# Stacking the half tile of layers 1 and 2, with new orders, in a DLRM interaction kernel

**Profile.** The page is one execution under the profiler, slowest core; times in us unless marked ns, Lnnn a source line. Parts: engine busy times, 40 slices in busy tenths (PEclk is TensorE's granted clock), DMA queues, the critical chain, the costliest instruction groups (busy, mean ns, idle before and its releaser), DMA issues.

```text
span 2473.3 us, 32883 instructions
## 1 busy us (share of the span) xinstructions
PE 2387.6 (97%) x8972; PEld 1625.0 (66%) x8972; DVE 2266.7 (92%) x2004; ACT 1460.1 (59%) x1738; POOL 2138.0 (86%) x1379
## 2 busy tenths in 40 slices
PE   0899999999999999999999999999999999999999
PEld 0566666666666666666666666666666666666666
DVE  1799999999999989999998999999999999999996
ACT  1456565565656556565665656656565665656664
POOL 6789898889898888999888988898899889988864
PEclk9999999999999999999999999999999999999999
DMA  3856665675756756765665756756765666856751
GB/s 89 290 181 220 228 221 192 192 230 182 260 193 202 230 173 212 239 206 186 211 226 180 251 182 201 240 178 223 236 197 191 211 224 190 264 172 200 241 177 38
DMA packets 277470, 504.67 MB, mean 204 GB/s; under 512 B 24736, under 2 KB 35504, under 8 KB 277184
## 3 DMA queue, kind: packets, MB, share of 16 engines
q1 hardware_dynamic: 256960, 499.02, 61.5%
q0 software_dynamic: 20480, 5.28, 1.9%
HBM read 478.66 MB, written 25.57 MB: 204 GB/s over the span
## 4 chain that ended last, share of the span: by engine, by line
PE 89%; POOL 6%; issue 3%; DMA 1%; DVE 1%; ACT 0%; POOLq 0%; SPq 0%; ACTq 0%
PE acc L829 85%; POOL emb L466 3%; POOL loP L476 3%; PE misc L869 1%; PE misc L877 1%; PE misc L870 1%; PE misc L838 1%; PE misc L884 0%; DMA rot<-x_scratch 0%; DVE zP L744 0%; DMA x_scratch<-x0T 0%; ACT hiD L590 0%; DVE zD L748 0%; DVE loD L756 0%; DMA emb<-in_tbl,ids_sb 0%
## 5 line engine op out<-in xcount | busy, mean ns | idle before, releaser
L476 POOL TENSOR_TENSOR loP<-zP,hiP 128x1024 fp32r<-128x1024 f32 (+1 forms) x576 | 1375.5, 2399 | 132.6 <-PE acc L829 95.3
L829 PE MATMUL acc<-zF,wF 128*128 128x512 f32 (+2 forms) x1920 | 902.6, 595 | 0.0
L585 ACT ACTIVATE hiP<-zP 128x1024 fp32r<-128x1024 f32 (+1 forms) x576 | 609.5, 1058 | 347.7 <-DVE zP L744 236.0
L590 ACT ACTIVATE hiD<-zD 128x1024 fp32r<-128x1024 f32 x448 | 460.0, 1027 | 535.0 <-DVE zD L748 319.2
L466 POOL DMA_INDIRECT emb<-in_tbl,ids_sb x640 | 608.8, 951 | 177.5 <-issue 148.7
L756 DVE TENSOR_TENSOR loD<-zD,hiD 128x1024 fp32r<-128x1024 f32 x448 | 547.8, 1223 | 74.7 <-ACT hiD L590 68.9
L829 PEld LDWEIGHTS acc<-zF,wF 128*128 128x128 f32 (+2 forms) x1920 | 361.6, 190 | 285.3 <-issue 247.8
L829 PE MATMUL acc<-hiP,wL 128*128 128x512 f32 (+1 forms) x1152 | 529.7, 460 | 3.5 <-ACT hiP L585 3.5
L829 PE MATMUL acc<-hiP,wH 128*128 128x512 f32 (+1 forms) x1152 | 453.9, 394 | 0.0
L829 PE MATMUL acc<-loP,wH 128*128 128x512 f32 (+1 forms) x1152 | 407.3, 435 | 13.0 <-POOL loP L476 12.7
L829 PE MATMUL acc<-hiD,wL 128*128 128x512 f32 x896 | 405.0, 452 | 4.4 <-ACT hiD L590 4.4
(11 more groups left out here) (73 smaller groups left out, 2141.7 us busy)
## 6 DMA issues: line engine op xcount, KB each, us to landing
bcB<-x_scratch SPq DMA_DIRECT2D x192, 1024.0 KB, 5.4
bcA<-x_scratch SPq DMA_DIRECT2D x128, 1024.0 KB
rot<-x_scratch SPq DMA_DIRECT2D x64, 1792.0 KB
x_scratch<-x0T SPq DMA_DIRECT2D x64, 390.0 KB
rep<-x_scratch SPq DMA_DIRECT2D x192, 78.0 KB
emb<-in_tbl,ids_sb POOLq DMA_INDIRECT x640, 2.4
bcA<-in_w_rows SPq DMA_DIRECT2D x2, 1280.0 KB, 9.0
wt<-in_W_top SPq DMA_DIRECT2D x2, 512.0 KB, 11.1
```

The source lines that it names most:

```text
L476: nc.gpsimd.tensor_tensor(loP[:rows, n % RPL, :, :], zP[:rows, n % RPZ, :, :], hiP[:rows, n % RPH, :, :].bitcast(F32), ALU.subtract).then_ ...
L585: nc.scalar.activation(hiP[:rows, n % RPH, :, :], zP[:rows, n % RPZ, :, :], ACT.Copy).then_inc(s_hiP, 1)
L590: nc.scalar.activation(hiD[:rows, n % RDH, :, :], zD[:rows, :, :], ACT.Copy).then_inc(s_hiD, 1)
L829: mm = nc.tensor.matmul(acc[:, layer, :], w, x, start=begin and t == 0, stop=end and t == len(terms) - 1)
```

**Starting point.**

- time, median of 3 runs: 2472.29 us (2472.19 to 2473.71)
- the profiled execution's own time: 2475.11 us
- its span: 2473.3 us
- TensorE busy: 2387.6 us, 97%, 8972 matmuls
- VectorE busy: 2266.7 us, 92%
- GpSimd busy: 2138.0 us, 86%
- ScalarE busy: 1460.1 us, 59%
- DMA: 504.67 MB, mean 204 GB/s

**Reference program.**

```python
def reference(...):
    def _L0_rec_ref(inputs, w0, w1, w2, b0, b1, b2):
        x0 = inputs                       # (2048, 39, 16)
        xk = inputs
        ...
        for idx, (W, b) in enumerate(params):      # three layers, 128 maps each
            z = jnp.einsum('bhd,bkd,hks->bsd', x0, xk, W) + b[None, :, None]
            z = jax.nn.relu(z)
            if idx != n_layers - 1:
                half = z.shape[1] // 2
                xk = z[:, :half, :]
                direct.append(z[:, half:, :])
            else:
                direct.append(z)
        return jnp.sum(jnp.concatenate(direct, axis=1), axis=-1)
    e = jnp.stack([tbl_0[ids[:, 0]], tbl_1[ids[:, 1]], ...], axis=1)   # 39 tables, rows of 16
    z = _L0_rec_ref(e, L0_rec_w0, L0_rec_w1, L0_rec_w2, L0_rec_b0, L0_rec_b1, L0_rec_b2)
    h = jnp.concatenate([z, dense_ctx], axis=1)
    h = jnp.maximum(h @ W_top1 + b_top1, 0.0)
    h = jnp.maximum(h @ W_top2 + b_top2, 0.0)
    return h @ W_top3
```

**Modification.** The half tile of layers 1 and 2 is made twice over: the load puts the same 64 rows of x0 in both halves of the tile, and the weights of rows 64 to 127 repeat those of rows 0 to 63. The pair that holds it is now split, of kind D in both layers. After ScalarE has rounded it, VectorE writes the remainder over the lower half of the rounded tile; TensorE then takes this tile in the "l" part only, with wL and with wH. An F pair stands where a D pair was, so each segment has as many pairs of each kind as before. All orders and places are new, zF has four buffers in place of two, loP three in place of two, and the scratch space for dynamic DMA is set to 8192.

```diff
--- before.py
+++ after.py
@@ -35,38 +35,38 @@
 
 VECTOR = {
     "0": "PFPF",
-    "H": "DPlDPlDFFl",
-    "1": "PDPFlFDPlDPFl",
+    "H": "DPlDFPlDFl",
+    "1": "PDFPlFDFPlPDl",
     "T": "PDFl",
 }
 
 
 TENSOR = (
-    "0h0 top1 top2 0h1 0h3 dense 0l0 Hh0 Hh1 Hh2 Hl0 0h2 0l2 Hl2 Hh3 Hh4 Hh5 Hl1 top3 half0 Hl4 Hh6 "
-    "1h1 1h3 1h0 Hl3 1h4 1h2 1l0 1l1 1h6 1h5 half1 1l5 1l2 1h9 1h7 1l6 1l7 1h8 1l8 Th2 Th0 Tl0 Th1 "
-    "Tl1"
+    "top2 top1 0h1 0h3 dense 0h0 Hh0 0l0 Hl0 0h2 Hh1 0l2 Hh2 Hh3 Hh4 Hl2 Hh6 top3 Hl1 half0 Hh5 1h0 "
+    "Hl5 1h2 1h1 Hl4 1h3 1l1 1l0 1h4 1h6 half1 1h5 1l3 1l5 1h8 1h7 1h9 1l7 1l9 1l8 Th0 Th1 Th2 Tl1 "
+    "Tl0"
 ).split()
 
 
 SCALAR_AT = {
-    "top2": ("H", 3),
-    "top3": ("1", 4),
-    "embD": ("1", 0),
-    "top1": ("1", 5),
-    "maps2": ("H", 2),
+    "dense": ("H", 2),
+    "maps2": ("H", 1),
+    "top3": ("1", 3),
+    "top2": ("H", 2),
     "maps0": ("H", 5),
+    "top1": ("T", 0),
+    "embD": ("H", 5),
+    "rep": ("T", 0),
     "maps1": ("0", 1),
-    "rep": ("T", 0),
     "half0": ("1", 2),
-    "half1": ("1", 7),
-    "dense": ("H", 2),
+    "half1": ("T", 2),
 }
 POOL_AT = {
-    "finish2": ("H", 1),
+    "finish2": ("H", 2),
     "add01": ("H", 0),
     "add2": ("H", 1),
 }
-RF, RPZ, RPH, RPL, RDH, RDL = 2, 3, 3, 2, 2, 2
+RF, RPZ, RPH, RPL, RDH, RDL = 4, 3, 3, 3, 2, 2
 COPIES = 5
 EARLY_FIELDS = 32
 AHEAD_FIELDS = 10
@@ -78,10 +78,10 @@
 
 
 SLOTS = [
-    2, 1, 0, 2, 1, 0, 0, 0, 3,
-    2, 0, 1, 2, 4, 1, 0, 0, 2,
-    2, 0, 0, 0, 4, 0, 0, 2, 0,
-    1, 2, 1, 1, 0, 2, 0, 0, 3,
+    1, 3, 0, 2, 1, 0, 0, 0, 5,
+    2, 0, 0, 0, 5, 1, 0, 0, 2,
+    2, 0, 0, 0, 5, 0, 0, 2, 0,
+    0, 4, 0, 0, 0, 2, 0, 0, 2,
 ]
 LATE_SLOTS, EARLY_FROM = 19, 22
 EARLY = sum(SLOTS[EARLY_FROM:])
@@ -99,6 +99,11 @@
 def tiles_of(seg, pos):
 
     return 1 if seg == "0" and pos == 3 else 2
+
+
+def stacked(seg, pos):
+
+    return LAYER[seg] > 0 and slot_of(seg, pos) == TILES // 2 - 1
 
 
 def slot_of(seg, pos):
@@ -362,9 +367,14 @@
                                  ).then_inc(s_bcA[k % 2], 16)
 
             def load_bcB(b, k, q):
-                sp.dma_start(bcB[:, GROUP * q:GROUP * (q + 1), :],
-                             x0_rows(5 * (q + 2), b * BCOLS + k * CHUNK,
-                                     [[PITCH, P], [11 * PITCH, GROUP], [1, CHUNK]])).then_inc(s_bcB[q], 16)
+                row, col = 5 * (q + 2), b * BCOLS + k * CHUNK
+                tiles = GROUP if q < GROUPS_B - 1 else GROUP - 1
+                sp.dma_start(bcB[:, GROUP * q:GROUP * q + tiles, :],
+                             x0_rows(row, col, [[PITCH, P], [11 * PITCH, tiles], [1, CHUNK]])).then_inc(s_bcB[q], 16)
+                if tiles < GROUP:
+                    sp.dma_start(bcB[:, GROUP * q + tiles, :],
+                                 x0_rows(row + 11 * tiles, col, [[0, 2], [PITCH, HALF], [1, CHUNK]])
+                                 ).then_inc(s_bcB[q], 16)
 
             def write_chunk(b, g, odd):
 
@@ -473,6 +483,12 @@
                 rows = P if LAYER[seg] else ROWS0
                 pool.wait_ge(s_hiP, st.count("P", n + 1))
                 wait_count(pool, s_usedP, st.count("P", n + 1 - RPL))
+                if stacked(seg, PAIRS[seg].index(("P", i))):
+                    nc.gpsimd.tensor_tensor(loP[:, n % RPL, 0, :], zP[:, n % RPZ, 0, :],
+                                            hiP[:, n % RPH, 0, :].bitcast(F32), ALU.subtract)
+                    nc.gpsimd.tensor_tensor(hiP[HALF:, n % RPH, 1, :], zP[HALF:, n % RPZ, 1, :],
+                                            hiP[HALF:, n % RPH, 1, :].bitcast(F32), ALU.subtract).then_inc(s_loP, 1)
+                    return
                 nc.gpsimd.tensor_tensor(loP[:rows, n % RPL, :, :], zP[:rows, n % RPZ, :, :],
                                         hiP[:rows, n % RPH, :, :].bitcast(F32), ALU.subtract).then_inc(s_loP, 1)
 
@@ -753,6 +769,12 @@
                 dve.wait_ge(s_hiD, st.count("D", n + 1))
                 wait_count(dve, s_usedD, st.count("D", n + 1 - RDL))
                 rows = P if LAYER[seg] else ROWS0
+                if stacked(seg, PAIRS[seg].index(("D", i))):
+                    nc.vector.tensor_tensor(loD[:, n % RDL, 0, :], zD[:, 0, :],
+                                            hiD[:, n % RDH, 0, :].bitcast(F32), ALU.subtract)
+                    nc.vector.tensor_tensor(hiD[HALF:, n % RDH, 1, :], zD[HALF:, 1, :],
+                                            hiD[HALF:, n % RDH, 1, :].bitcast(F32), ALU.subtract).then_inc(s_loD, 1)
+                    return
                 nc.vector.tensor_tensor(loD[:rows, n % RDL, :, :], zD[:rows, :, :],
                                         hiD[:rows, n % RDH, :, :].bitcast(F32),
                                         ALU.subtract).then_inc(s_loD, 1)
@@ -775,7 +797,8 @@
                         lows += 1
                         continue
                     if seg == "1" and pos >= DOUBLE and pos % 2 == 0:
-                        dve.wait_ge(s_bcB[(pos - DOUBLE) // 2], 16 * c + 16)
+                        q = (pos - DOUBLE) // 2
+                        dve.wait_ge(s_bcB[q], (16 if q < GROUPS_B - 1 else 32) * (c + 1))
                     multiply(st, seg, pos)
                     pos += 1
 
@@ -823,8 +846,14 @@
                 if kind != "F":
                     weights = [wL, wH] if part == "h" else [wH]
                 pe.wait_ge(ready, st.count(kind, n + 1))
+                halves = kind != "F" and stacked(seg, pos)
                 terms = [(x[:rows, weight(seg, pos, j)[1], :], z[:, j, :])
-                         for j in range(tiles_of(seg, pos)) for x in weights]
+                         for j in range(1 if halves else tiles_of(seg, pos)) for x in weights]
+                if kind == "F" and stacked(seg, pos):
+                    terms[1] = (wF[:HALF, weight(seg, pos, 1)[1], :], z[:HALF, 1, :])
+                if halves and part == "l":
+                    both = (hiP if kind == "P" else hiD)[:, n % (RPH if kind == "P" else RDH), 1, :]
+                    terms += [(x[:, weight(seg, pos, 1)[1], :], both) for x in (wL, wH)]
                 for t, (w, x) in enumerate(terms):
                     mm = nc.tensor.matmul(acc[:, layer, :], w, x, start=begin and t == 0,
                                           stop=end and t == len(terms) - 1)
@@ -962,7 +991,7 @@
     for layer in (1, 2):
         w = np.asarray(inputs[f"L0_rec_w{layer}"])
         tiles = w[(p[:, None] + offset[None, :]) % FIELDS, (p % HALF)[:, None]]
-        tiles[HALF:, TILES - 1] = 0.0
+        tiles[HALF:, TILES - 1] = tiles[:HALF, TILES - 1]
         out[f"w{layer}_rows"] = tiles
     w = np.asarray(inputs["L0_rec_w0"])
     rows, columns = (np.zeros((P, TILES0, P), np.float32) for _ in range(2))
@@ -982,7 +1011,7 @@
     import concourse.bacc as bacc
     from concourse.bass_utils import run_bass_kernel_spmd
 
-    nc = bacc.Bacc("TRN2", target_bir_lowering=False, num_devices=1)
+    nc = bacc.Bacc("TRN2", target_bir_lowering=False, num_devices=1, dynamic_dma_scratch_size=8192)
     arrays, ins = {}, {}
 
     columns = np.concatenate([np.asarray(inputs[name]).reshape(-1, P).T for name in _COLUMNS], axis=1)
```

**Effect.** Slower: a run takes 2.0% more time than it did.

The changed kernel takes 2523.36 us (median of 4 runs, 2522.21 to 2524.53) against 2472.95 us in the same comparison: ratio 1.0203, 95% interval 1.0188 to 1.0219. The forecast was 2441 us.

What follows compares the result with a forecast made beforehand. The prediction took TensorE to bound the kernel, busy 1194.42 of 1200 us. From 2472.3 us it took 29 for removed matmuls and 2 for deeper buffers, giving 2441 us, range 2424 to 2461.

Steps and rivals of the forecast that it cites:

- The same pairs, bytes and products remain: Whole kernel: pairs, bytes moved and products were said to stay as before; no time was added for them.
- 128 matmuls less, 29 us, all on the path that sets the end: TensorE, layers 1 and 2: one rounded pass less per layer and step, 128 of 8972 matmuls at 0.228 us, saving 29 us.
- Two more VectorE operations said to fit in its idle time: VectorE, stacked pair's remainder: two 512-column operations, about 0.13 us more twice a step, 16 us in all, absorbed by idle time.
- GpSimd at 1053.97 of 1200 us: GpSimd's busy time, gather issue time on top; its nine remainders and ten gathers a step were said to stay.
- The way to the other side: Bursts of five gathers and half the descriptor space delay loP; TensorE waits 0.55 us more per step: 2478 us, slower 0.06.
- 2 us for the buffers: Deeper zF and loP buffers take back 2 us of TensorE's waits for GpSimd; the new order can cost as much.

**Why the prediction was wrong.**

**The main cause.** The kernel is slower because the half tile, made twice over in the load, comes by one transfer whose outermost dimension is 2. That transfer keeps 2 of the 16 DMA engines busy (share 0.13, 51 GB/s, about 5 us for 256 KB), once in each step. With the same bytes moved by two transfers of 64 rows the kernel took 2469.92 us in place of 2523.36, 53.4 us less. With the half tile made twice over (the stacking) but the orders, buffers and scratch space of before, the same edit gave 2472.77 in place of 2531.75. The Trainium skill, "DMA: Bandwidth & Descriptors", section "Why a DMA increments its semaphore by 16 and not by 1", says that a transfer is spread over the largest number of engines, up to 16, that divides the slowest dimension (of a size above 1) of both sides; that gives 2 for this load and 16 for one of 64 rows. The trace agrees: 2/16 is 0.125, and the profile shows 0.13.

**How it reaches TensorE.** Most of it goes through a load of 19.5 KB that nobody would suspect. The indices of the next block are queued right behind the slow transfer and land after 8.3 us in place of 4.8. GpSimd needs them at a fixed place in its order, and waits 5.4 us per block in place of 1.1. The remainders that it makes (loP) then come late, and TensorE's waits for them grow from 12.7 to 63.1 us; with the two transfers of 64 rows they are 14.3. With the index load moved ahead of the slow transfer, and nothing else, the kernel took 2482.5 us, so about 41 of the 53 us go this way. The split is rough: there GpSimd doesn't wait for the indices at all, where it still waits 23.9 us with the two transfers. The rest shows in part as waits of VectorE for the tile itself (8.9 us).

Not all of the 53 us is TensorE standing still. It was idle 137.6 us of the span (2521.9 - 2384.3) against 93.7 with the two transfers (2468.4 - 2374.7), 44 more, and the same 8844 matmuls kept it busy 9.6 us longer. The granted clock is 0.990 against 0.997: after some of the stalls it runs at the lower level for a while, as the rows at the end show.

**"The same pairs, bytes and products remain."** This is the step that failed. It is true word for word, and the sum took from it that the loads cost the same. The bytes remain (504.67 MB before, 504.66 after); the shape of one load didn't, and with it went the number of engines that moved it. The diff had it in plain sight, `[[0, 2], [PITCH, HALF], [1, CHUNK]]`, and no term of the sum stood for it. It isn't the only one: without the slow load the kernel is at 2469.92 us, still above the range that ended at 2461.

**128 matmuls less, 29 us, all on the path that sets the end.** The count held exactly (8972 to 8844), and a pass still takes 0.23 us where TensorE runs on. But the 29 us aren't collected, even with both costs of the half tile's new treatment taken away: with the two transfers and with VectorE's remainder in one operation the kernel took 2454.33 us, only 6.9 us below the 2461.27 us of the kernel that has the new orders and the half tile in three passes as before. Where the other 22 us stay was not settled. The rows point at GpSimd: TensorE's weight loads waited 36.3 us for loP in the first of these two and 15.6 in the second, and TensorE had 73% of the chain that ended last against 90%. No run took GpSimd's work away.

**Two more VectorE operations said to fit in its idle time.** They didn't. The two short operations were priced at 16 us in all and put at nothing, since VectorE was idle 5% of the time. One operation in place of the two took the time from 2469.92 to 2454.33 us, 15.6 us less. That this is so near to 16 is luck. The price was taken from durations (twice 676 ns against 1223, so 0.13 us, twice a step). By the starts, the pair of short remainders fills 1.43 us in layer 1 where one operation fills 1.14, 0.29 more, and costs nothing in layer 2, where the next operation waits for ScalarE's maps and starts 1.55 us after the remainder began either way. So it is once a step, 64 x 0.29 = 19 us. And the 5% isn't free: it is mostly waits for ScalarE's rounding, 67.9 us before and 70.0 with the two transfers.

Why short remainders don't overlap isn't shown. Being short isn't enough: a multiplication of 78 x 512 starts 0.60 us before the next operation, though it lasts 0.68. The second remainder begins at row 64, where all others begin at row 0; no run tried this. The Trainium skill, "VectorE: DVE Perf Modes", section "The TRN2 errata — SBUF-src ops pay a fixed extra latency per instruction", says that many small tiles pay per tile what a large one pays once. The trace agrees in kind: two remainders of 512 columns fill 1.43 us where one of 1024 fills 1.14.

**GpSimd at 1053.97 of 1200 us.** Read as 88% busy this looks like room for a stall. But its gathers leave gaps of 0.16 to 0.30 us that aren't counted as busy; they are most of the 148.7 us in the whole run of before in which it waited for nothing that the profile shows. Counted by what it waited for instead, about 104 us of the 2280 from 120 to 2400 us, it was occupied 95% of the time: 7 us free per block of 149. A new wait of 4.3 us per block comes as a lump at one place, and 50 us more of TensorE waiting for loP came with it. So it wasn't made good.

**The way to the other side.** The prediction's case for a slower kernel was that GpSimd, with its gathers in bursts of five and less space for descriptors, delivers loP late; it was priced at 2478 us with a chance of 0.06. Its last link was right, GpSimd late with loP and TensorE waiting. Its cause was not: the bursts and the scratch space of 8192 are also in the kernel with the new orders and no stacking, which took 2461.27 us, 12.8 us less than before. The prediction counted 2 us for the buffers and said that the new order could cost as much, so this term was too small, on the good side.

So the steps from kernel to kernel are: 2474.09 before, -12.8 for orders, buffers and scratch space, -6.9 for the matmuls saved, +15.6 for the two short operations, and +53.4 for the load by two engines, 2523.4 in all. They are differences of neighbours and have to add up. The times come from three comparisons, in which the kernel before took 2472.95, 2474.09 and 2473.51 us, so each is good to about 1 us.

**What to carry to other kernels.**

Look at the shape of each load that a change touches as closely as at its bytes: an outermost dimension of 2 left one engine in eight at work, and here a repetition was much better written as two transfers that each begin with 64 rows. What such a transfer delays is whatever stands behind it in the queue, so look in the list of waits for small loads that got slow. Before a saving on the bound engine is booked, count the others by what they wait for, not by their busy share, price added operations by the distance between starts, and look whether the next operation waits for something else anyway.

**What the runs showed of the hardware.**

- Two DMA engines alone moved 51 GB/s, 25 each, while all 16 reached 401 GB/s (with the two transfers) and 408 (in the kernel after). A load of 19.5 KB queued right behind landed after 8.3 us in place of 4.8, and one of 8 KB after 10.5 in place of 5.4.
- VectorE's full operations of 1024 columns last 1.21 us and start 1.13 apart. A multiplication of 512 columns lasts 0.68 and the next starts 0.60 later, but two remainders of 512 columns, the second from row 64 on, last 0.69 and take 0.71 and 0.73.
- TensorE's clock made some of the stalls longer. In the kernel after, TensorE waits 2.94 us for loP and then runs with its matmuls about 0.43 us apart in place of 0.23 until 1273 us. Timeline of TensorE, and the windows around it:

```profile
1267.00 0.39 PE L858 MATMUL acc<-hiD,wH 128*128 128x512 f32 x1
1270.33 1.22 PE L858 MATMUL acc<-loP,wH 128*128 128x512 f32 x2 [2.94 <-POOL loP L492]
...
1272.20 0.63 PE L858 MATMUL acc<-hiP,wL 128*128 128x512 f32 x1
1272.62 0.63 PE L858 MATMUL acc<-hiP,wH 128*128 128x512 f32 x1
```

```profile
1268.00:1270.00 2.00, 0.00 (x0) 0.00 (x0) 0.00 (x1) 0.00 (x0) 2.00 (x1) 1.00 1.05 390
1270.00:1272.00 2.00, 1.68 (x4) 1.39 (x5) 1.70 (x2) 0.36 (x1) 2.00 (x2) 0.50 0.43 142
1272.00:1274.00 2.00, 2.00 (x7) 1.54 (x7) 2.00 (x3) 2.00 (x3) 2.00 (x2) 0.65 0.00 0
```

  The granted clock of 0.50 is the lower of the two levels, 1.2 GHz. A wait of the same length that ended at 1425 us was followed by full clock, so not every stall pays this. Over the whole span the clock was 0.990 in the kernel after and 0.997 with the two transfers.
